# A feature-interaction tower on one core: cheaper digits for the small tables, biases loaded first, one pair of rows moved ahead

### Which function is being tuned?

```python
e = stack([tbl_f[ids[:, f]] for f in range(39)], axis=1)      # 512 x 39 x 16
x0 = xk = e
for W, b in ((w0, b0), (w1, b1), (w2, b2)):                   # w0: 39x39x128, w1 and w2: 39x64x128
    z = relu(einsum('bhd,bkd,hks->bsd', x0, xk, W) + b)
    # layers 0 and 1: the first 64 maps are the next xk, the others go to the output; layer 2: all go
logit = sum(concatenate(direct, axis=1), axis=-1)
h = concatenate([logit, dense_ctx], axis=1)
h = relu(h @ W_top1 + b_top1); h = relu(h @ W_top2 + b_top2)
y = h @ W_top3
```

### Which lines change?

The high digit is worked out by arithmetic on 21 numbers per sample (a scaled value rounded by adding and taking away a large constant), in place of a comparison with 126 steps, a difference and a sum over them. The 21 high digits are transposed once and copied; a matmul with a broadcast column of an identity spreads each one over the partitions, and a comparison with the partition's number makes the one-hot matrix, in place of 21 transposes of the indicators and a copy. VectorE makes the spread identity that ScalarE made before, and four memsets stand at later places. ScalarE issues the loads of the biases and of some small weights at the begin, not after the first product. ScalarE copies the transposed x0 before the first `x0a` copies. 56 idle transposes, not 24, stand ahead of x0's transposes. In the prologue, the last pair of layer 1 (tiles 16 and 17) stands before all groups of block 1's layer 0, not behind the first of them, and its rows are loaded ahead of block 1's.

```diff
+ROUND = 1.5 * 2 ** 23
-IDLE_TURNS = 24
+IDLE_TURNS = 56
...
-    prologue = apart(layer(0, 0)) + apart(with_next(0))
+    prologue = apart(layer(0, 0)) + apart(layer(1, 0)) + layer(0, 1)[:AHEAD]
...
             for g in GROUPS[1]:
-                if g == GROUPS[1][-1]:
-                    sp.wait_ge(s_dram, 2 * 16)
-                    sp.wait_ge(s_prod, run.products(run.find(0, 0)[-1]))
-                    load_x0a(1)
-                    for t in (0, 1):
-                        load_x0b(1, t)
                 if g[0] == KEPT_T:
                     sp.wait_ge(s_wlow, N_LOW)
                 for t in g:
                     load_x0rep(0, t)
-            for t in range(2, B_RING):
-                load_x0b(1, t)
+            sp.wait_ge(s_dram, 2 * 16)
+            sp.wait_ge(s_prod, run.products(run.find(0, 0)[-1]))
+            heads(1)
             rest_of_x0b(1, run, 1)
...
-            pool.iota(steps, [[LOW, HIGHS + 1]], base=0, channel_multiplier=0,
+            pool.iota(row_number, [[0, 1]], base=0, channel_multiplier=1,
...
             act.dma_start(w0_rows[F:], cin_w[0][0:SHIFTS]).then_inc(s_wdram, 16)
...
+            act.wait_ge(s_spread, 5)
...
-            act.wait_ge(s_prod, 1)
             for l in range(3):
                 act.dma_start(bias[:, l:l + 1], cin_b[l].rearrange("(p o) -> p o", o=1)).then_inc(s_bias, 16)
...
             def copy_turns(n):
                 for r, (i, dims, bank) in turns[n:n + CH]:
+                    act.wait_ge(s_x0cut, min(r + 1, CH))
                     act.wait_ge(s_turned, r + 1)
...
+            copy_turns(0)
             for c in range(CH):
                 act.wait_ge(s_chosen, c + 1)
                 act.activation(x0a[0:F * SH_PER, c * BANK:(c + 1) * BANK],
                                z[0][0:F * SH_PER, c * BANK:(c + 1) * BANK], ACT.Copy).then_inc(s_x0first, 1)
-            copy_turns(0)
             write_rows(0, s_dram_first)
...
+            dve.memset(spread[:].bitcast(F32), 0.0).then_inc(s_spread, 1)
...
+            dve.tensor_scalar(scaled, small_ids, -(LOW - 1) / 2, 1.0 / LOW, ALU.add, ALU.mult).then_inc(s_numbers, 1)
+            dve.tensor_scalar(lows, scaled, ROUND, None, ALU.add).then_inc(s_numbers, 1)
+            dve.tensor_scalar(highs, lows, -ROUND, None, ALU.add).then_inc(s_numbers, 1)
+            dve.tensor_scalar(scaled, highs, -float(LOW), None, ALU.mult).then_inc(s_numbers, 1)
+            dve.tensor_tensor(lows, scaled, small_ids, ALU.add).then_inc(s_numbers, 1)
+            dve.tensor_copy(high_rows, spare[1][0:N_S, 0:P]).then_inc(s_high_rows, 1)
-            dve.tensor_tensor(reached, small_ids.unsqueeze(2).broadcast_to((P, N_S, HIGHS + 1)),
-                              steps.unsqueeze(1).broadcast_to((P, N_S, HIGHS + 1)), ALU.is_ge
-                              ).then_inc(s_numbers, 1)
-            dve.tensor_tensor(is_high, reached[:, :, 0:HIGHS], reached[:, :, 1:HIGHS + 1], ALU.subtract
-                              ).then_inc(s_numbers, 1)
-            dve.tensor_reduce(highs, reached[:, :, 1:HIGHS + 1], AX_X, ALU.add).then_inc(s_numbers, 1)
...
-                dve.tensor_copy(high_t[:, part, :], bank.rearrange("p (f b) -> p f b", b=P)
-                                ).then_inc(s_high_copied, 1)
+                dve.tensor_scalar(high_t[:, part, :], bank.rearrange("p (f b) -> p f b", b=P),
+                                  row_number[0:HIGHS, :], None, ALU.is_equal).then_inc(s_high_copied, 1)
+            dve.memset(w0_sum, 0.0).then_inc(s_zero, 1)
+            dve.memset(w0_turned, 0.0).then_inc(s_zero, 1)
...
             find(N_S // PICKS - 1)
+            dve.memset(x0_cut[0:LO_ROWS, :].bitcast(F32), 0.0).then_inc(s_zero, 1)
+            dve.memset(x0rep[MAPS:P, STACK, :], 0.0).then_inc(s_zero, 1)
...
+            pe.transpose(spare[1][0:N_S, 0:P], highs, ident[:]).then_inc(s_high_turned, 1)
             for i, part in enumerate(per_bank):
                 for j, f in enumerate(range(N_S)[part]):
-                    mm = pe.transpose(high_bank(i)[0:HIGHS, j * P:(j + 1) * P], is_high[:, f, :], ident[:])
+                    mm = pe.matmul(high_bank(i)[0:HIGHS, j * P:(j + 1) * P],
+                                   spread[0:N_S, f:f + 1].broadcast_to((N_S, HIGHS)), high_rows,
+                                   start=True, stop=True)
```

More of the change, by code:

```diff
@@ L271, in cin_tower @@
         W0_T = TILES[0] * S_OUT
-        parts = room((N_S * LOW * D, N_S * (HIGHS + 1), N_S * HIGHS, N_S * LOW, N_S, N_S, N_S, N_S * P), W0_T)
+        parts = room((N_S * LOW * D, N_S * LOW, N_S, N_S, N_S, N_S, N_S * P), W0_T)
         small_tables = next(parts).rearrange("p (f c) -> p f c", c=LOW * D)
-        reached = next(parts).rearrange("p (f j) -> p f j", j=HIGHS + 1)
-        is_high = next(parts).rearrange("p (f j) -> p f j", j=HIGHS)
         is_low = next(parts).rearrange("p (f j) -> p f j", j=LOW)
-        small_ids, highs, lows = next(parts), next(parts), next(parts)
+        small_ids, scaled, highs, lows = next(parts), next(parts), next(parts), next(parts)
         high_t = next(parts)[0:HIGHS, :].rearrange("p (f b) -> p f b", b=P)
@@ L280, in cin_tower @@
             "p (i f l d) -> p i f l d", i=2, f=PICKS, d=D)
-        steps = x0a[:, 0:HIGHS + 1]
-        lows_all = x0a[:, HIGHS + 1:HIGHS + 1 + LOW]
+        row_number = x0a[:, 0:1]
+        lows_all = x0a[:, 1:1 + LOW]
+        high_rows = high[0:N_S, 0, 0:P]
         banks = psum("banks", [P, 8 * BANK])
@@ L300, in cin_tower @@
         s_ident = sem("identity_made")
-        s_iota = sem("row_number_steps_made")
+        s_iota = sem("row_numbers_and_low_digits_listed")
         s_tables = [sem(f"small_tables{i}_loaded") for i in range(N_S // PICKS)]
@@ L304, in cin_tower @@
         s_numbers = sem("row_numbers_cut")
-        s_high_turned = sem("high_indicators_transposed")
-        s_high_copied = sem("high_indicators_copied")
+        s_high_turned = sem("high_numbers_transposed")
+        s_high_rows = sem("high_numbers_copied")
+        s_high_spread = sem("high_numbers_spread")
+        s_high_copied = sem("high_indicators_made")
         s_candidates = sem("candidates_made")
@@ L596, in _ @@
             pairs(0, 1, TILES[0], SH_PER, 1)
+            for l in range(3):
+                act.dma_start(bias[:, l:l + 1], cin_b[l].rearrange("(p o) -> p o", o=1)).then_inc(s_bias, 16)
+            for m in range(H1 // P):
+                act.dma_start(bias[:, 3 + m:4 + m],
+                              b_top1[m * P:(m + 1) * P].rearrange("(p o) -> p o", o=1)).then_inc(s_bias, 16)
+            for m in range(H2 // P):
+                act.dma_start(bias[:, 3 + H1 // P + m:4 + H1 // P + m],
+                              b_top2[m * P:(m + 1) * P].rearrange("(p o) -> p o", o=1)).then_inc(s_bias, 16)
+            act.dma_start(wt_dense, W_top1[2 * P:2 * P + DENSE, :]).then_inc(s_mlpw, 16)
+            for c in range(H2 // P):
+                act.dma_start(wt3[:, c:c + 1], W_top3[c * P:(c + 1) * P, :]).then_inc(s_mlpw, 16)
             def copy_x0t(r, before):
@@ L622, in write_rows @@
                                   ).then_inc(done, 16)
+            act.wait_ge(s_zero, 3)
             for c, (r, (i, dims, bank)) in enumerate(turns[0:CH]):
@@ L743, in _ @@
         def _(dve):
[L744 to L749, removed]
+            dve.memset(spread[:].bitcast(F32), 0.0).then_inc(s_spread, 1)
+            dve.wait_ge(s_ident, 2)
+            dve.wait_ge(s_spread, 1)
+            for first in (0, LO_ROWS):
+                rows = slice(first, first + F)
+                for i in range(2):
+                    dve.tensor_copy(spread[rows, i * F:(i + 1) * F], ident[rows, rows]).then_inc(s_spread, 1)
             dve.wait_ge(s_ids, 16)
@@ L754, in _ @@
             dve.wait_ge(s_ids_cast, len(runs_of_small))
-            dve.wait_ge(s_iota, 2)
-            dve.tensor_tensor(reached, small_ids.unsqueeze(2).broadcast_to((P, N_S, HIGHS + 1)),
-                              steps.unsqueeze(1).broadcast_to((P, N_S, HIGHS + 1)), ALU.is_ge
-                              ).then_inc(s_numbers, 1)
-            dve.wait_ge(s_numbers, 1)
-            dve.tensor_tensor(is_high, reached[:, :, 0:HIGHS], reached[:, :, 1:HIGHS + 1], ALU.subtract
-                              ).then_inc(s_numbers, 1)
-            dve.tensor_reduce(highs, reached[:, :, 1:HIGHS + 1], AX_X, ALU.add).then_inc(s_numbers, 1)
[L763 to L766, removed]
+            dve.tensor_scalar(scaled, small_ids, -(LOW - 1) / 2, 1.0 / LOW, ALU.add, ALU.mult).then_inc(s_numbers, 1)
+            dve.wait_ge(s_numbers, 1)
+            dve.tensor_scalar(lows, scaled, ROUND, None, ALU.add).then_inc(s_numbers, 1)
+            dve.wait_ge(s_numbers, 2)
+            dve.tensor_scalar(highs, lows, -ROUND, None, ALU.add).then_inc(s_numbers, 1)
+            dve.wait_ge(s_numbers, 3)
+            dve.tensor_scalar(scaled, highs, -float(LOW), None, ALU.mult).then_inc(s_numbers, 1)
+            dve.wait_ge(s_numbers, 4)
```

(25 more changed lines are left out.)

### What did one profiled run look like?

One profiled execution on the slowest core, in us unless ns is written; L12 is line 12 of the kernel. 1 busy time (PEld: TensorE's weight loads), 2 busy tenths in 40 slices (PEclk: granted clock), 3 DMA queues, 4 the chain that ended last, 5 costly groups with the idle time before them and its releaser, 6 DMA issues.

```text
span 709.5 us, 6563 instructions
## 1 busy us (share of the span) xinstructions
PE 669.1 (94%) x1979; PEld 358.0 (50%) x1979; DVE 602.4 (85%) x346; ACT 206.7 (29%) x234; POOL 219.0 (31%) x143
## 2 busy tenths in 40 slices
PE   3595979999999999999999999999999999999997
PEld 3542544555545555555455555555554545454454
DVE  8763968998899889999899889988999899797480
ACT  1042213432232224222342224322422234223221
POOL 7567850028888300068788100000000000000000
PEclk9977999999999999999999999999999999999997
DMA  6679985996399828985599449973899269900000
GB/s 205 173 179 230 236 225 135 236 239 175 104 240 236 226 81 188 231 201 184 141 237 241 134 123 237 237 203 110 193 236 269 68 157 239 243 27 0 1 0 2
DMA packets 50501, 120.99 MB, mean 171 GB/s; under 512 B 11346, under 2 KB 22956, under 8 KB 50373
## 3 DMA queue, kind: packets, MB, share of 16 engines
q1 hardware_dynamic: 42951, 115.88, 65.2%
q10 hardware_dynamic: 3212, 3.77, 1.8%
q0 software_dynamic: 4320, 1.11, 1.6%
HBM read 118.17 MB, written 4.91 MB: 173 GB/s over the span
## 4 chain that ended last, share of the span: by engine, by line
PE 86%; DMA 5%; POOL 3%; issue 3%; DVE 2%; ACT 0%; SPq 0%; DVEq 0%
PE banks L995 81%; DMA x0b<-x_dram 4%; POOL emb L560 3%; DVE prod L897 1%; PE banks L1082 1%; PE banks L1076 1%; PE banks L952 1%; PE banks L1075 1%; DVE low L853 1%; DMA emb<-in_tbl_dram,ids_sb 1%; PE banks L966 1%; PE banks L961 0%; PE banks L1078 0%; DMA ids_sb<-in_ids_dram 0%; PE banks L1088 0%
## 5 line engine op out<-in xcount | busy, mean ns | idle before, releaser
L995 PE MATMUL banks<-prod,w_whole 128*128 128x512 f32 (+1 forms) x1056 | 472.5, 599 | 8.6 <-DVE prod L897 8.5
L897 DVE TENSOR_TENSOR prod<-x0rep,xk 128x2048 f32<-128x2048 f32 (+1 forms) x161 | 360.0, 2274 | 34.3 <-ACT xk L667 17.1
L995 PEld LDWEIGHTS banks<-prod,w_whole 128*128 128x128 f32 (+1 forms) x1056 | 202.0, 192 | 236.8 <-issue 228.5
L560 POOL DMA_INDIRECT emb<-in_tbl_dram,ids_sb x135 | 218.0, 1615 | 173.8 <-PE banks L952 122.3
L703 ACT ACTIVATE high<-prod 128x2048 fp32r<-128x2048 f32 x48 | 91.7, 1910 | 216.1 <-DVE prod L897 135.8
L853 DVE TENSOR_TENSOR low<-prod,high 128x2048 fp32r<-128x2048 f32 x48 | 109.9, 2289 | 28.9 <-ACT high L703 28.9
L995 PE MATMUL banks<-high,w_high 128*128 128x512 f32 x192 | 76.7, 480 | 0.4 <-ACT high L703 0.4
L667 ACT ACTIVATE xk<-banks,bias 64x512 f32<-64x512 f32 x64 | 43.6, 682 | 104.7 <-PE banks L995 88.3
L897 DVE TENSOR_TENSOR prod<-x0b,x0a 117x2048 f32<-117x2048 f32 (+1 forms) x28 | 56.6, 2021 | 9.2 <-DMA x0b<-x_dram 9.2
L995 PE MATMUL banks<-high,w_low 128*128 128x512 f32 x192 | 59.6, 392 | 0.0
L995 PE MATMUL banks<-low,w_high 128*128 128x512 f32 x192 | 52.5, 396 | 5.4 <-DVE low L853 5.4
(11 more groups left out here) (75 smaller groups left out, 185.8 us busy)
## 6 DMA issues: line engine op xcount, KB each, us to landing
x0rep<-x_dram SPq DMA_DIRECT2D x312, 256.0 KB, 9.8
x0b<-x_dram SPq DMA_DIRECT2D x49, 468.0 KB
x0a<-x_dram SPq DMA_DIRECT2D x7, 468.0 KB
emb<-in_tbl_dram,ids_sb POOLq DMA_INDIRECT x135
x_dram<-turned SPq DMA_DIRECT2D x12, 156.0 KB
w_whole<-in_L_rec_w_dram SPq DMA_DIRECT2D x4, 256.0 KB, 3.5
x0rep<-in_L_rec_w_dram SPq DMA_DIRECT2D x6, 128.0 KB, 3.5
w_cols<-in_L_rec_w_dram ACTq DMA_DIRECT2D x1, 760.5 KB
```

The costliest lines, as they stand in the source:

```text
L560: pool.indirect_dma_start(emb[:, f, :], None, tables[f], bass.IndirectOffsetOnAxis(ap=column(f), axis=0)).then_inc(s_gather, 16)
L897: dve.tensor_tensor(dst, in0, in1, ALU.mult).then_inc(s_prod, 1)
L995: mm = pe.matmul(z[l][:, cols], weights, data[:, cols], start=start, stop=stop)
```

### What were the times without the change?

| | us |
|---|---|
| median of 3 runs | 711.07 (710.72 to 712.1) |
| the profiled execution's own time | 711.34 |
| its span in the profile | 709.5 |
| TensorE (PE) busy | 669.1 (94%) |
| VectorE (DVE) busy | 602.4 (85%) |
| ScalarE (ACT) busy | 206.7 (29%) |
| GpSimd (POOL) busy | 219.0 (31%) |
| DMA | 120.99 MB, mean 171 GB/s |
| chain that ended last | PE 86%; DMA 5%; POOL 3%; issue 3%; DVE 2% |

### What was expected?

Gathers, transfers and order were taken to set the start of TensorE's steady part; 3.7 + 2.4 - 0.9 = 5.2 us, carried to the end by TensorE's unbroken work, gave 705.9 us, between 702.5 and 709.3.

### Faster or slower?

Change in run time: -0.62%.

With all of the change the kernel took 705.92 us (median of 13 runs, 703.02 to 708.84) beside 710.92 us for the kernel before (median of 13 runs, 705.06 to 713.83): a ratio of 0.9938, 95% interval 0.9916 to 0.996. The profiled execution after took 706.57 us, its span is 704.8 us (709.5 before). TensorE is busy 675.2 us (96%), VectorE 596.2 (85%), ScalarE 205.9, GpSimd 218.5; the bytes moved are the same, 120.99 MB.

A forecast was written before the change was run, and what follows sets the result against it.

The forecast's parts named there:

- Step 1: Kernel start: two slow gathers fall to about 0.94 us, the last lands about 4 us earlier, at 29 us.
- The clock of the first transposes: Kernel start: longer idle turns keep TensorE's clock up for the first transposes, 1 to 2 us more.
- Step 2: Transfers from 35 to 45 us: 3.3 us of room, so layer 1's row stream ends only 3 to 4 earlier.
- Step 3: Prologue order: with pair (16,17) first its product starts near 94.3, gaining 2.4 us; about 1 us goes back.
- The early biases: Start of layer 1: up to 4.3 us sooner, but hidden behind the transfers, so counted as zero.

The follow-up runs named there:

- 375: Changed kernel with the old digits (126-step comparison, 21 transposes) put back and three one-column memsets added: 701.30 us, ratio 0.9869.
- 376: Kernel before with nine one-column memsets of an unused tile added to VectorE's program: 709.54 us beside 711.12, ratio 0.9977.
- 362: Changed kernel with VectorE's 12 subtractions for the low weights joined to one: 700.40 us, ratio 0.9862.
- 367: The kernel before, without the change: 710.92 us.
- 373: The changed kernel (705.92 us), also with the old order (708.83), late biases (708.86) or 24 idle transposes (704.12).

### Why was the prediction right or wrong?

The prediction said 705.9 us, the measurement 705.92, within the range and on the side forecast. That the two agree so closely is luck: the lead at the end of the prologue was 7.1 us and not 5.2, one part that was counted as zero is worth 2.9, and a cost that no term had took about 3.5 back.

**The main cause of the outcome** is an earlier end of the prologue: TensorE takes up the low part of pair (14,15) at 94.00 us and not at 101.21. Two parts of the change are shown to carry it. With the old order of the last pair put back alone the kernel took 708.83 us, with the biases loaded late again alone 708.86, each 2.9 us more than the changed kernel. A third was not run alone: ScalarE copies the transposed x0 before its first copies for `x0a`. In the traces this copy starts 3.3 us earlier (35.02 and not 38.35), of which the transposes' earlier end explains 1.65, and the stream of layer 1's rows begins 2.8 us earlier. Against it stands one cost that the change brought: VectorE's program has 6 compiled instructions more, and a stop of VectorE of about 3.6 us, which hangs on the number of its instructions, now falls where TensorE needs VectorE next. With 11 VectorE instructions taken out and the same elements computed the kernel took 700.40 us, 5.5 less. In the trace this gap costs 5.2 us after and 1.6 before, so the change gave about 3.5 us of its 7 back there. Followed along the two traces, TensorE is 7.1 us ahead at the end of the prologue, 6.2 after the first pass of the loop (VectorE waits 0.91 us for block 2's rows at 169.65 and TensorE 0.48 behind it), 2.8 behind the gap (652.63 against 655.39 us), and 4.5 at the last sums (696.95 against 701.43), since between 680 and 700 us TensorE ran at a clock of 1.00 and not 0.91 in the executions profiled; the spans differ by 4.7.

**Step 1, the gathers land 4 us earlier and x0's transposes with them.** Half right. The two slow gathers became 0.94 us each, and the last was issued 4.3 us earlier. That VectorE's large operations slow them was read rightly: with those put back the gathers took 2.79 and 2.63 us beside the comparison and the difference, which read two SBUF operands each, and 0.95 beside the sum with one. The small tables' path ended 3.3 us earlier, as forecast (its last sums at 27.25 and not at 30.65). The Trainium skill, page GPSIMD Engine Reference, section Key points, says that GpSimd shares its SBUF interfaces with VectorE and contends with VectorE instructions that have two SBUF inputs; the traces agree. But the transposes started only 0.6 us earlier, at 32.79, since 56 idle transposes, begun at 25.2, stood ahead of them until 32.86. With 24 idle ones they started at 29.31 and the kernel took 704.12 us. The prediction read the idle ones as a gain of clock and never worked out when they end. With the old digits put back and no stop of VectorE the kernel took 701.30 us, as fast as the one with new digits and no stop (700.40): behind 56 idle transposes the digits bring nothing. What they bring with 24, where x0's transposes can start as early as the faster gathers allow, was not run.

**The clock of the first transposes, 1 to 2 us.** At the lower end in size: 2.20 us and not 3.23 for 32 transposes, at a granted clock of 1.00 and not 0.50. But 24 idle transposes gave the same 2.20 us with the new digits. Before, TensorE idled 4.01 us between the idle transposes and x0's, while the last gathers landed; that idle time is what is gone in both.

**Step 2, the transfers have 3.3 us of room, so the rows come 3 to 4 us earlier.** Right in kind, a little short in size, and the 3.7 us that stand in the sum are more than the 3.3 of room that were worked out. The stream began 2.8 us earlier, though x0's transposes began only 0.6 earlier. The DMA share between 35 and 45 us rose to 0.83, pair (14,15) was multiplied 4.3 us earlier, and the products of the last pairs of layer 1 waited 1.11, 2.23 and 1.87 us for rows. By share only 1.6 of the 3.3 us of room were filled; by bytes, 230 and not 161 GB/s over 10 us are 0.69 MB more, which is 3 us at 230 GB/s (an estimate).

**Step 3, the order gains 2.4 us and gives 0.9 back.** Right in mechanism, half in size: 1.5 us net were forecast, and with the old order alone the kernel took 2.9 more. TensorE came back 2.5 us later in that trace, and the wait that I had put at 1 us, for block 1's tiles 4 and 5, is there in the changed kernel with 1.49 us at 107.01. Yet nothing is given back: at the same step of the first pass of the loop the old order is 3.1 us behind (124.06 against 120.96), as its matmuls behind the longer wait ran slower (four of the low part took 2.07 us and not 1.21).

**The early biases count as zero.** Wrong, and this is the step that failed most clearly. I took the 4.3 us of the kernel before and found them hidden behind the rows. But the wait is not a fixed 4.3 us: when the rows' stream starts earlier, biases asked for behind it come later. With the biases late in the changed kernel, layer 1's first input xk started at 66.52 us and not at 55.17 (61.88 in the kernel before, whose stream began 4.5 us later), no product waited for rows after that, and the time was 2.9 us longer. The early biases are what lets the earlier stream count.

**What no step had:** a stop of VectorE that hangs on the number of its instructions. The prediction let TensorE's unbroken work carry the gain to the end. It lost 5.2 us at one gap that no operand explains (1.6 in the kernel before). Shown is that the stop goes away with 11 instructions fewer or, in the kernel before, nine more. That VectorE waits there for its own instructions is read from a packet of the instruction queue in the idle time, in every kernel that stops.

Left open: why the programs of 375 and 376 VectorE instructions load three blocks right behind the loop and have no gap, why that of 362 loads one there and the next near 604 us beside a working VectorE, while those of 367 and 373 load one and then stand still at place 321; why the clock near the end was 0.91 in the execution profiled of the kernel before and 1.00 in that after; what ScalarE's new order of copies is worth alone; and what the early biases are worth without the earlier stream.

### What carries over to other kernels?

Before a wait is called hidden, ask what the change does to the wait itself: a small load behind a large stream gets later as the stream gets earlier, so load it first. Idle matmuls that keep the clock up have an end of their own: compare it with the time at which their successor's data land, and fit it again when those data come earlier. When the gain of a prologue shrinks on the way, look for an idle time that ends on nothing or on an engine long done, with a packet of the instruction queue inside it; then add or join a few instructions ahead of it and measure again, and give no verdict on a part of a change before its number of instructions is set apart from what it computes.

### What was not expected of the hardware?

VectorE stopped for 3.78 us (before) and 3.63 us (after) in straight code, 25 and 19 instructions behind the end of the loop, with a packet of the instruction queue in the idle time; TensorE paid 1.6 and 5.2 us for it. Eleven instructions fewer, or nine more that do nothing useful, removed the stop: 5.5 and 1.6 us for no change of the work. The Trainium skill, page Runtime: NRT & Kernel Launch, section Instruction fetch mechanics, says that instructions are streamed in blocks and that the cost of crossing into the next is mostly hidden. If the stop is such a crossing, it was not hidden in five of the eight kernels profiled (those of 367 and 373 instructions), and was in three. By that sentence alone the changed kernel, less the 5.2 us of its gap, would take about 700.7 us; it took 705.92, and the measurement decides. The 700.7 are an estimate; the kernel with 11 instructions fewer took 700.40.

VectorE's gap is named in the profile once as "issue" (before) and once as a wait for TensorE's tiles (after), at the same place of the program: the name of a releaser is a guess where the engine named had long been done.

With biases of 0.5 KB asked for 3.7 us behind the start of the rows' stream, their first reader started 11.3 us later than with biases asked for first, and 4.6 us later than with biases asked for as the stream began.

A gather's issue on GpSimd took 2.6 to 3.5 us beside VectorE operations with two operands in SBUF and 0.94 to 0.95 beside one of the same length with one operand.
